# The moments of two norms in one pair of VectorE operations, an iteration later

### Which function is being tuned?

```python
def _layer(x, src, tgt, etype, rel_emb, W, gamma, beta, relu):
    ...
    out = jax.ops.segment_sum(h_ref, tgt, num_segments=x.shape[0])
    ...
    out = out / jnp.maximum(deg, 1.0)[:, None]
    out = out @ W.T
    out = out + x
    mu = jnp.mean(out, axis=-1, keepdims=True)
    var = jnp.mean((out - mu) ** 2, axis=-1, keepdims=True)
    out = (out - mu) / jnp.sqrt(var + LN_EPS) * gamma + beta
    if relu:
        out = jax.nn.relu(out)
    return out
...
x = _layer(x0, src, tgt, edge_type, rel_emb, W1, ln1_g, ln1_b, relu=True)
x = _layer(x, src, tgt, edge_type, rel_emb, W2, ln2_g, ln2_b, relu=False)
...
x = _layernorm(x + _L3_gnn_ref(...), axis=-1)
```

### What does the change do?

In `d3`, the three steps of a norm get stages of their own. Moments are no longer made at the end of the iteration behind a drain of their own, but in the next iteration, between the drain that follows `add_beta` and the statistics. In `d3b` one pair of operations makes them for both norms: for the group at lag 6 of the first norm and for the group at lag 10 of the second, four groups earlier, which has the same slot; the last four groups of the second norm get a pair of their own. The semaphore `o2` goes, and GpSimd waits for the second norm on `var`, four counts further on.

```diff
-                    "d3b": "root0 root2 iv nT mm var rstd unit scaled shifted res2 o2 rstd2 norm"}[phase].split()
+                    "d3b": "root0 root2 iv nT mm var rstd unit scaled shifted res2 rstd2 norm"}[phase].split()
             made = {name: GROUPS for name in used}
+            if phase == "d3b":
+                made["var"] = GROUPS + 4
...
-            def power(phase, n, ready, done):
+            def power(phase, n, ready, done, behind=0):
...
-                    held(*s[ready](i + 1))
+                    held(*s[ready](i + 1 + behind))
...
-                                                      (power("d3b", 2, "o2", "rstd2"), 10)]))
+                                                      (power("d3b", 2, "var", "rstd2", 4), 10)]))
...
-                pipeline(dve, GROUPS, 8, [(average(s, 4, None, 2), 3), (add_beta, 9)] +
-                         row_stats((5, 0, products_d3, s["var"], s["mm"]), *([(9, 2, aff, s["o2"])] if layer else []), behind=0))
+                def put_moments(lns, at):
+                    dve.tensor_scalar(negmean[:, lns, at, :], mv[:, lns, at, :, 0:1].rearrange("p n k a -> p (n k a)"), -1.0, None, ALU.mult)
+                    dve.tensor_scalar(vare[:, lns, at, :], mv[:, lns, at, :, 1:2].rearrange("p n k a -> p (n k a)"), EPS, None, ALU.add)\
+                       .then_inc(s["var"].sem, 1)
+
+                def moments_of_both(i, q, slot):
+                    put_moments(slice(0, 3, 2) if layer and later(i, 4) else slice(0, 1), slot % 4)
+
+                def moments_at_last(i, q, slot):
+                    if isinstance(i, int) and i >= GROUPS - 4:
+                        put_moments(slice(2, 3), slot % 4)
+
+                def sum_rows(n, buf):
+                    def stage(i, q, slot):
+                        if not n:
+                            dve.wait_ge(*s["mm"](i + 1))
+                        for k in range(K):
+                            dve.bn_stats(stat[:, n, k, :], buf[:, slot % buf.shape[1], k, :])
+                    return stage
+
+                def join_halves(n):
+                    def stage(i, q, slot):
+                        for k in range(K):
+                            dve.bn_aggr(mv[:, n, slot % 4, k, :], stat[:, n, k, :])
+                    return stage
+
+                second = [(sum_rows(2, aff), 9)] if layer else []
+                pipeline(dve, GROUPS, 8, [(average(s, 4, None, 2), 3), (add_beta, 9), SETTLE, (moments_of_both, 6)] +
+                         ([(moments_at_last, 10)] if layer else []) + [(sum_rows(0, products_d3), 5)] + second +
+                         [SETTLE, (join_halves(0), 5)] + ([(join_halves(2), 9)] if layer else []))
```

More of the change, by code:

```diff
@@ L1227, in add_beta @@
                     dve.tensor_tensor(a, a, rows_of(6 + slot % 2), ALU.add).then_inc(s["res2"].sem, 1)
-                pipeline(dve, GROUPS, 8, [(average(s, 4, None, 2), 3), (add_beta, 9)] +
-                         row_stats((5, 0, products_d3, s["var"], s["mm"]), *([(9, 2, aff, s["o2"])] if layer else []), behind=0))
+                def put_moments(lns, at):
+                    dve.tensor_scalar(negmean[:, lns, at, :], mv[:, lns, at, :, 0:1].rearrange("p n k a -> p n (k a)"), -1.0, None, ALU.mult)
+                    dve.tensor_scalar(vare[:, lns, at, :], mv[:, lns, at, :, 1:2].rearrange("p n k a -> p n (k a)"), EPS, None, ALU.add)\
+                       .then_inc(s["var"].sem, 1)
[20 more added lines that the diff above has]
+                         [SETTLE, (join_halves(0), 5)] + ([(join_halves(2), 9)] if layer else []))
             def nodes(phase):
```

### What does the profiler show before the change?

How to read it: one execution, slowest core, us unless ns; L and a number is a source line. 1 busy time by engine, 2 the same in 40 slices (tenths; PEclk the granted TensorE clock), 3 DMA queues, 4 the chain that set the end, 5 groups by cost and what they waited for, 6 DMA issues and landing times.

```text
span 4457.0 us, 90138 instructions
## 1 busy us (share of the span) xinstructions
PE 3674.5 (82%) x18750; PEld 2270.9 (51%) x18858; DVE 3424.2 (77%) x13253; ACT 2163.0 (49%) x4510; POOL 2959.5 (66%) x3411
## 2 busy tenths in 40 slices
PE   4674999997789997778999999995788774788776
PEld 1221444885335554336888888884234441334443
DVE  8896654567656777546888888888887888879898
ACT  0000467332267886443555555553256562366666
POOL 4764643776777998774555555555775776758787
PEclk6877999998999998999999999997899997999998
DMA  3334567785367885453444344442477773577775
GB/s 85 96 89 76 175 219 266 252 280 176 109 207 254 263 264 173 146 173 128 129 131 132 123 129 132 128 123 73 145 221 248 236 239 105 178 242 250 233 239 184
DMA packets 522494, 785.64 MB, mean 176 GB/s; under 512 B 127956, under 2 KB 182883, under 8 KB 522043
## 3 DMA queue, kind: packets, MB, share of 16 engines
q1 hardware_dynamic: 305178, 506.78, 36.1%
q10 hardware_dynamic: 162769, 169.41, 11.3%
q0 software_dynamic: 54096, 104.47, 8.6%
HBM read 468.04 MB, written 311.51 MB: 175 GB/s over the span
## 4 chain that ended last, share of the span: by engine, by line
PE 42%; DVE 20%; POOL 14%; issue 12%; DVEq 6%; DMA 4%; POOLq 1%; ACT 1%; ACTq 0%; SPq 0%; another core or an unknown queue 0%
PE ps L1525 14%; DVEq L68 5%; POOL got L708 5%; DVE stat L1105 5%; PE ps L1676 4%; PE ps L1677 4%; POOL records_by_dst L658 4%; DVE hit L1054 3%; POOL x2T L723 3%; PE ps L1655 2%; PE ps L1686 2%; POOL rstd L743 2%; PE ps L1697 2%; PE ps L1592 2%; PE ps L1591 2%
## 5 line engine op out<-in xcount | busy, mean ns | idle before, releaser
L743 POOL TENSOR_TENSOR rstd<-vare,neg_half 128x4 f32<-128x4 f32 x686 | 697.0, 1016 | 476.5 <-DVE vare L1118 475.6
L1525 PE MATMUL ps<-hit,got 128*128 128x512 bf16 x1148 | 455.6, 397 | 240.9 <-DVE hit L1054 120.1
L1293 ACT ACTIVATE evac<-ps 128x512 f32<-128x512 f32 x392 | 234.0, 597 | 676.7 <-PE ps L1525 657.1
L1525 PE MATMUL ps<-hit,rest 128*128 128x512 bf16 x1148 | 457.3, 398 | 101.9 <-DVE hit L1054 100.8
L1146 DVE TENSOR_TENSOR nT<-sums,ps 128x512 f32<-128x512 f32 x490 | 335.6, 685 | 238.6 <-PE ps L1570 145.1
L708 POOL DMA_INDIRECT got<-nodes_l,sorted_by_dst x392 | 394.8, 1007 | 162.3 <-issue 116.0
L1525 PE MATMUL ps<-hit,tail 128*128 128x512 bf16 x1148 | 455.9, 397 | 1.4 <-issue 0.2
L1525 PEld LDWEIGHTS ps<-hit,got 128*128 x1172 | 118.2, 101 | 593.0 <-issue 497.5
L1278 ACT ACTIVATE ps<-zeros 128x512 f32<-128x512 f32 x588 | 344.3, 598 | 36.0 <-POOLq L425 14.8
L708 POOL DMA_INDIRECT got_pair<-in_x,sorted_by_dst x196 | 200.5, 1023 | 199.0 <-PE ps L1525 126.9
L1315 ACT ACTIVATE aff<-ps,shift,rstd 128x128 f32<-128x128 f32 x784 | 290.6, 448 | 21.8 <-POOL shift L746 21.8
(11 more groups left out here) (276 smaller groups left out, 10167.7 us busy)
## 6 DMA issues: line engine op xcount, KB each, us to landing
nodes_l<-xout SPq DMA_DIRECT2D x196, 256.0 KB, 3.0
xin<-nodes_l SPq DMA_DIRECT2D x196, 256.0 KB, 2.8
sums<-sums_l SPq DMA_DIRECT2D x196, 256.0 KB, 2.8
sums_l0a<-evac_pair ACTq DMA_DIRECT2D x98, 256.0 KB
sums_l<-evac_pair ACTq DMA_DIRECT2D x98, 256.0 KB
sums<-sums_l0a SPq DMA_DIRECT2D x98, 256.0 KB
sums_l0b<-evac ACTq DMA_DIRECT2D x98, 256.0 KB
sums<-sums_l0b SPq DMA_DIRECT2D x98, 256.0 KB
```

The source lines that it names most:

```text
L743: pool.tensor_tensor(rstd[:, n, at, :], vare[:, n, at, :], neg_half[:, :], ALU.pow)\
L1293: act.activation(w.evac[h][:, slot, :], ps[:, BANKS * h + g % BANKS, :], ACT.Copy).then_inc(s["out"].sem, 1)
L1525: last = pe.matmul(into, part.rearrange("p a d -> p (a d)"), w.hit[:, i % w.hits, :], start=False, stop=False, skip_group_check=True)
```

### What were the times without the change?

| | before |
|---|---|
| median time | 4470.17 us |
| the profiled execution's own time | 4458.84 us |
| its span | 4457.0 us |
| TensorE matmul busy | 3674.5 us (82%) |
| VectorE busy | 3424.2 us (77%) |
| GpSimd busy | 2959.5 us (66%) |
| ScalarE busy | 2163.0 us (49%) |
| 3400 to 3690 us, inside `d3a`: VectorE, GpSimd busy | 246.84, 219.97 of 290 us |
| 4040 to 4440 us, inside `d3b`: VectorE, GpSimd busy | 363.48, 326.85 of 400 us |

### What did the forecast say?

The prediction took VectorE and GpSimd, both nearly full and tied to each other in the last layer's two node phases, as the bound. About 9 us off the first phase and some 2 off the second made 11: 4459 us, range 4430 to 4468.

### Did it help?

New time over old: 1.0122, so slower.

The changed kernel takes 4522.65 us (median of six runs, 4517.01 to 4527.49) against 4468.49 us of the kernel before, measured beside it: 1.0122 times as long, with a 95% interval of 1.0109 to 1.0135. The change costs 54 us.

What follows compares the result with a forecast made beforehand.

Steps and rivals of the forecast that it cites:

- VectorE's first moment operation is held until GpSimd's scaling ends: Second node phase: VectorE held, then GpSimd waits 0.27 us; GpSimd's loop sets the 4.26 us period, which stays.
- The rival, that the two ends only coincide: Both node phases: VectorE sets the pace, some 41 us come off, 4429 us; a faster end had chance 0.40.
- in the first phase VectorE sets the pace and would save 0.1 us in each of 98 iterations: First node phase, period 3.03 us: a drain less shortens GpSimd's 0.38 us wait; about 9 us off.
- The other side: Slower end: moments newly wait for the scaled rows ahead of them; no size given, held unlikely, chance 0.05.
- some 2 us would come off where VectorE restarts its loop: Second node phase: the only saving expected there, some 2 us, since GpSimd's loop stays as long as before.

### Why was the prediction wrong?

The forecast was 4459 us, 11 less; it became 54 us more. The main cause is in the first of the two node phases (`d3a`), which became 38 us longer: VectorE's addition of the shift there (`aff<-aff,b`) has both operands in SBUF, it is held while GpSimd multiplies by gamma (the scaling), and the change put the moments, for which GpSimd's power waits, behind it. One run shows it: with that addition reading its second operand from PSUM instead, which leaves the shift out and keeps all else as changed, it took 0.68 us instead of 1.63, the phase's period fell from 3.70 to 2.92 us and the phase from 349.5 to 282.3 us, and the kernel took 4453.5 us instead of 4522.7.

- That VectorE's first moment operation is held until GpSimd's scaling ends, in the second phase (`d3b`), was right, and so was what follows from it: VectorE got shorter, was held longer in that operation (0.66 instead of 0.31 us), and the period stayed (4.26 and 4.27 us). That is why an iteration with a drain and two operations less brought nothing there. The rival, that the two ends only coincide, does not stand: in the changed kernel 87 of these operations began under a scaling, and each ended 0.03 us after it, whether it lasted 0.17 or 1.25 us.
- That in the first phase VectorE sets the pace and would save 0.1 us in each of 98 iterations was the step that failed: the period grew by 0.67 us. The forecast counted drains and operations, and took only the moments to be subject to the hold. Before, the addition began during the power (0.69 us, not held), since the power was released by moments that stood ahead of it. After the change the loop is: scaling ends, 0.56 us of addition, drain, moments, 1.06 us in all until the power starts, and 2.64 us from there to the end of the next scaling: 3.70 us, as measured. Without the hold the period would have been the forecast 2.93 us or so, as the 2.92 us of the run with PSUM shows. Even then the sum had that phase too small: it was 29 us shorter than before in that run, and not 9, chiefly because four pauses at the restarts of VectorE's loop, 13.9 us before, were gone.
- The other side was named, a wait of the moments for the scaled rows ahead of them, but called unlikely and given no time. It is close to what happened: not a wait for a semaphore, but the addition to those rows standing under the scaling of the next group. The closed loop could be seen in the diff, since the moments now stand behind an operation that follows GpSimd's work, and GpSimd's work follows the moments.
- That some 2 us would come off where VectorE restarts its loop in the second phase failed too, as a term with the wrong sign: the four pauses grew from 11.6 to 29.1 us, 17.5 us more where that phase lost 15. With 64 drains put once ahead of the same loop they were 15.4 us, and the kernel was 15.5 us faster than the changed one. So 13.7 of the 17.5 us hang on the place of the loop in the instruction stream, which any edit that adds or takes VectorE instructions ahead of it moves: a pause of the changed kernel held two packets of the instruction queue, a pause of the shifted loop one. With the first phase alone put back the pauses were 16.4 us, and the kernel took 4469.9 us against 4466.1 before, no difference that the interval shows: the second phase's part of the change is worth about nothing.

The Trainium skill, "SBUF — State Buffer", section "Who interferes with whom", says that a VectorE instruction with two SBUF inputs contends with a GpSimd instruction that reads SBUF, and that one of the two is blocked. The runs agree for the scaling: beside it the addition took 1.63 us with both inputs in SBUF and 0.68 with one in PSUM. For the power they agree only in part: in the kernel before, the addition began 0.4 us after the power's start, and neither was longer for it (0.69 and 1.01 us).

### What carries over to other kernels?

Before moving an operation that another engine waits for, look at what it will stand behind, and at what that other engine runs then: follow the loop once around with the durations. Where VectorE and GpSimd both work from SBUF, two operations that never overlapped may hold each other once their order changes: the addition of 0.68 us became one of 1.63. A duration measured while they lie apart is no price for them side by side, and an operand in PSUM can take VectorE out of it, as it did here (0.68 us again). And a change of a few microseconds in a long program should be read phase by phase, since moving a loop in the instruction stream was worth 15 us here.

### What did the runs show of the hardware?

The hold works in both directions, and what is held depends on the start. VectorE's addition with both operands in SBUF took 1.63 us when GpSimd's scaling ran already. With the moments put ahead of the addition in the first phase it took 0.68 us, and GpSimd's power, which was issued 0.27 us into it, took 1.28 instead of 1.01 us. An addition that began 0.4 us after the power's start, as in the kernel before, was not held by it (0.69 us). The trace shows no wait for any of this, only longer durations: it counts as busy time.

The first phase's loop, a little shorter, became free of instruction loads. Traffic by queue from 3490 to 3640 us, inside the first phase (packets, MB, share of the 16 engines' time), of the kernel before, whose VectorE loop has 296 instructions a pass in the trace:

```profile
q1 hardware_dynamic: 19848, 35.77, 77.4%
q14 instruction: 14, 0.11, 0.4%
```

And of the changed kernel, with 280:

```profile
q1 hardware_dynamic: 17744, 31.98, 69.7%
```

No instruction packet is left, and VectorE's idle time before the averages of that phase for which the profile shows no wait fell from 15.7 us (13.9 of them in the four pauses at the restarts) to 0.2; the hold cost more than that gave back. The same loop with 280 instructions has none in the runs with PSUM, with the moments ahead and with the 64 drains, and with 296 instructions it has them again in the run with the first phase put back; whether the length or the place does it was not separated here. The second phase's loop (472 instructions before, 424 after) kept its loads, and its pauses: each pause lasted 2.8 to 3.1 us with one instruction packet before, 6.6 to 7.8 us with two in the changed kernel, and 3.3 to 4.6 us with one when the same loop was shifted by 64 instructions. "Runtime: NRT & Kernel Launch" of the Trainium skill, section "Instruction fetch mechanics", says that a taken branch to a target outside what the engine holds must wait for a load. The pauses at each restart and the packets in them agree.
